# Summing of messages in a graph network: wide compare, eight row buffers, two load queues

## What was changed

`segment_sums(k, 1)` becomes `sum_messages(k)`. The subtraction and the four one-hots of a group become one instruction over 128x512 elements. The row buffers go from 4 to 8, and the loads from one group ahead to six; SyncE issues those of even groups, ScalarE those of odd ones. One-hots keep 4 buffers but are made two groups ahead of the sum, where it was one.

```diff
-        segment_sums(k, 1)
+        sum_messages(k)
```

More of the change, by code:

```diff
@@ L1306, in segment_sums, with _, load, one_hot @@
         per_slot(k.since, k.pool_done, 16 * KG, 0)
+def sum_messages(k):
+    nc, o = k.nc, 1
+    LOAD, HOT, SUM, ADD = 6, 2, 1, 0
+    S, H = 2 * U, U
+    stages = Stages(k, dict(onehot_ready=HOT, summed=SUM, added=ADD, kept=ADD))
+    onehot_ready, summed, added, kept = stages.sems
+    wait, start = stages.wait, stages.start
+    loads_in = k.loads_in
+    s_load = [k.since(x) for x in loads_in]
+    with ExitStack() as own:
+        rows, hot = k.sb(own, "m_rows", [P, S, KG, MW]), k.sb(own, "m_hot", [P, H, KG, P])
+        cur = k.sb(own, "m_cur", [P, U, D])
+        spread = [P, KG, P]
+        with nc.Block() as block:
+            @block.sync
+            def _(sp):
+                now = Counts(sp)
+                def load(g, a):
+                    if a % 2 == 0:
+                        wait(sp, now, summed, g, a, S)
+                        e0 = first_edge(sp, k, o, g + a)
+                        sp.dma_start(rows[:, a % S, :, :].rearrange("p q c -> p (q c)"),
+                                     k.mrec[bass.ds(e0, GE), :].rearrange("(p q) c -> p (q c)", q=KG)).then_inc(loads_in[a % S], 16)
+                skewed(sp, (LOAD, load), counts=now, turn=S)
+                for u in range(S):
+                    sp.wait_ge(loads_in[u], s_load[u] + len(range(u, NG + LOAD, S)) * 16)
+            @block.vector
+            def _(dve):
+                now = Counts(dve)
+                k.link(dve, nc.vector.memset(cur[:, :, :], 0.0))
+                k.link(dve, nc.vector.memset(k.acc[:, :, :], 0.0))
+                start(dve, onehot_ready, added)
+                def one_hot(g, a):
+                    u = a % S
+                    dve.wait_ge(loads_in[u], now(g, s_load[u] + 16 * (a // S + 1), 16 // S))
[4 more added lines that the diff above has]
+                        .then_inc(onehot_ready, 1)
+                def add(g, a):
+                    u = a % U
+                    wait(dve, now, summed, g, a)
+                    wait(dve, now, added, g, a, 1)
+                    wait(dve, now, kept, g, a, U)
+                    nc.vector.scalar_tensor_tensor(cur[:, u, :], cur[:, (u - 1) % U, :], k.gsame[o][:, bass.ds(g + a, 1)],
+                                                   k.psum[a % 2][:, 0:D], ALU.mult, ALU.add).then_inc(added, 1)
+                skewed(dve, (HOT, one_hot), (ADD, add), counts=now, turn=S)
+            @block.scalar
+            def _(act):
+                now = Counts(act)
+                start(act, kept)
+                def keep(g, a):
+                    wait(act, now, added, g, a)
+                    act.sem_inc(k.loading, 1)
+                    wait(act, now, kept, g, a, 1)
+                    act.sem_inc(k.loading, 1)
+                    w = window(act, k, o, g + a)
+                    nc.scalar.activation(k.acc[:, w, 0:D], cur[:, a % U, :].unsqueeze(1), ACT.Copy).then_inc(kept, 1)
+                def load(g, a):
+                    if a % 2:
+                        wait(act, now, summed, g, a, S)
[3 more added lines that the diff above has]
+                skewed(act, (LOAD, load), (ADD, keep), counts=now, turn=S)
+            @block.tensor
+            def _(pe):
+                now = Counts(pe)
+                start(pe, summed)
+                def total(g, a):
+                    u = a % S
+                    wait(pe, now, onehot_ready, g, a)
+                    wait(pe, now, added, g, a, 2)
+                    for q in range(KG):
+                        last = nc.tensor.matmul(k.psum[a % 2][:, 0:D], hot[:, a % H, q, :], rows[:, u, q, 0:D],
+                                                start=q == 0, stop=q == KG - 1)
+                    last.then_inc(summed, 1)
+                skewed(pe, (SUM, total), counts=now, turn=S)
+    for u in range(S):
+        k.since.passed(16 * len(range(u, NG + LOAD, S)), loads_in[u])
```

## The computation

```python
x_ij = x[idx_j] * W_ij                                           # 200000 x 128 messages
out = jax.ops.segment_sum(x_ij, idx_i, num_segments=N_ATOMS)     # 6250 x 128 sums
```

## The kernel as it stood

| what | us |
| --- | --- |
| time, median of 3 (10696.42 to 10699.24) | 10697.26 |
| the profiled execution's own time | 10699.23 |
| its span | 10697.5 |
| the stage of the change, first to last of its TensorE instructions | 4948.8 to 5631.0 |

### Its profile

How to read it: one execution, slowest core, us unless ns; L and a number is a source line. 1 busy time by engine, 2 the same in 40 slices (tenths; PEclk the granted TensorE clock), 3 DMA queues, 4 the chain that set the end, 5 groups by cost and what they waited for, 6 DMA issues and landing times. The chain is left out here.

```text
span 10697.5 us, 246299 instructions
## 1 busy us (share of the span) xinstructions
PE 6820.1 (64%) x56215; PEld 5318.5 (50%) x56216; DVE 7982.2 (75%) x31391; ACT 4853.1 (45%) x9638; POOL 6811.6 (64%) x7104
## 2 busy tenths in 40 slices
PE   0222222224888888886776777777772888888885
PEld 0222222223555555555665666666661666666663
DVE  7444444445888888887887999999987888888874
ACT  3000000003777777773225777777762444444431
POOL 0777777773777777773002777777761777777772
PEclk9999999998988888888998999999996999999996
DMA  3333333344222222223661222222252333223345
GB/s 120 81 80 80 80 80 80 80 77 41 62 60 60 58 58 58 58 56 90 175 176 46 67 67 67 65 66 66 66 59 27 67 67 67 67 67 67 68 63 40
DMA packets 1038732, 770.62 MB, mean 72 GB/s; under 512 B 698525, under 2 KB 868862, under 8 KB 1038293
## 3 DMA queue, kind: packets, MB, share of 16 engines
q0 software_dynamic: 254976, 513.00, 21.0%
q1 hardware_dynamic: 783701, 257.02, 11.0%
HBM read 584.14 MB, written 155.84 MB: 69 GB/s over the span
## 5 line engine op out<-in xcount | busy, mean ns | idle before, releaser
L1596 POOL DMA_INDIRECT a_far<-node_table,a_rows x1784 | 1684.2, 944 | 1474.0 <-DMA a_rows<-edge_records 898.3
L1834 POOL DMA_INDIRECT r_far<-node_table,r_rows x1784 | 1695.5, 950 | 791.6 <-issue 538.5
L1384 POOL DMA_INDIRECT message_records<-f_msg,f_index x1760 | 1748.1, 993 | 669.1 <-issue 524.0
L1212 POOL DMA_INDIRECT sum_far<-split_table,sum_rows x1760 | 1667.5, 947 | 667.7 <-issue 629.8
L1297 PE MATMUL banks<-sum_far,sum_hot 128*128 128x128 bf16 x5280 | 635.2, 309 | 1708.3 <-DMA sum_far<-split_table,sum_rows 1708.3
L1279 ACT ACTIVATE acc<-sum_cur 128x128 f32 x880 | 272.2, 309 | 2753.1 <-DVE sum_cur L1241 2418.0
L1297 PEld LDWEIGHTS banks<-sum_far,sum_hot 128*128 128x128 bf16 x5280 | 527.8, 142 | 1815.7 <-issue 875.0
L1241 DVE SCALAR_TENSOR_TENSOR sum_cur<-sum_cur,gsame,banks 128x128 f32<-128x128 f32 x880 | 304.0, 345 | 1254.5 <-PE banks L1297 1252.8
L1963 PE MATMUL banks<-near,r_hot_t 128*128 x5328 | 677.1, 227 | 146.7 <-DVE r_kind_t L1863 126.2
L1233 DVE TENSOR_SCALAR sum_hot<-iota_b,sum_rel 128x128 bf16<-128x128 bf16 (+1 forms) x3528 | 718.0, 275 | 31.3
L1523 PE MATMUL banks<-near,f_hot_t 128*128 x5292 | 494.7, 246 | 385.6 <-ACT f_hot_t L1459 342.3
(11 more groups left out here) (341 smaller groups left out, 19126.6 us busy)
## 6 DMA issues: line engine op xcount, KB each, us to landing
sum_rows<-message_records SPq DMA_DIRECT2D x441, 264.0 KB, 2.8
acc<-a_cur SPq DMA_DIRECT2D x440, 65.0 KB
acc<-r_cur SPq DMA_DIRECT2D x440, 65.0 KB
a_far<-node_table,a_rows POOLq DMA_INDIRECT x1784
r_far<-node_table,r_rows POOLq DMA_INDIRECT x1784
sum_far<-split_table,sum_rows POOLq DMA_INDIRECT x1760
message_records<-f_msg,f_index POOLq DMA_INDIRECT x1760
f_attr<-edge_attributes SPq DMA_DIRECT2D x447, 40.0 KB
```

Source lines behind the costliest of these rows:

```text
L1212: pool.indirect_dma_start(far[:, u, q, :], None, k.table3[:, :], bass.IndirectOffsetOnAxis(ap=rows[:, u, q, C_SRC:C_SRC + 1].bitcast(I32), ...
L1384: pool.indirect_dma_start(k.mrec[:, :], bass.IndirectOffsetOnAxis(ap=index[:, u, q:q + 1], axis=0), msg[:, u, q, :], None, bounds_check=ED ...
L1596: pool.indirect_dma_start(far[:, u, q, 0:D], None, k.table[:, :], bass.IndirectOffsetOnAxis(ap=rows[:, u, q, C_SRC:C_SRC + 1].bitcast(I32) ...
L1834: pool.indirect_dma_start(far[:, u, q, 0:D], None, k.table[:, :], bass.IndirectOffsetOnAxis(ap=rows[:, u, q, M_DST - M_SRC:M_DST - M_SRC + ...
```

## On the chip

The edit hardly moved the run time (+0.44%).

The changed kernel takes 10,743.48 us (median of 8, 10,736.88 to 10,749.72) against 10,696.63 us for the kernel before in the same comparison: ratio 1.0044, 95% interval 1.0033 to 1.0055. It is slower by 47 us. The profiled execution has a span of 10,741.9 us, 44 us more than the span before.

What follows compares the result with a forecast made beforehand. With VectorE's bound removed, ScalarE's sequencer was taken to bound the message stage: 3.2 us per two groups, about 220 x 3.25 = 715 us, 33 us longer, a little less at its edges. Predicted 10,725 us, range 10,600 to 10,775.

Steps and rivals of the forecast that it cites:

- ScalarE's chain: Message stage: ScalarE's semaphores, window register load, copy and every second load issue, 3.2 us per two groups, 1.62 a group.
- VectorE bounds it, and the change takes that bound away.: Message stage: VectorE's instructions sum to 1.45 of 1.55 us a group; the wide compare leaves it needing 1.03 us.
- Loading six groups ahead removes the wait for rows.: Message stage: VectorE's largest idle piece, 44.6 us waiting for row loads, disappears with the earlier loads.
- ScalarE's pair costs 3.2 us, the stage 715 us.: Message stage: two groups cost ScalarE 1.15 + 0.9 + 0.36 + 0.8 us; the stage becomes 33 us longer.
- A little less at its edges.: Edges of the message stage: the kernel grows a little less than the stage's 33 us.
- TensorE at most 1.17 us, the DMA engines about 1.03 us a group.: Message stage: estimated needs of TensorE (513.4/440) and of the DMA engines (176 GB/s at a share of 0.67).
- The way to the other side: Message stage: ScalarE's latencies vanish when it never waits; pair 2.6 us, stage 572 us, kernel about 10,587 us.
- The rival after the result: Message stage, posed with the experiments: row transfers themselves are slow or crowd each other; SyncE-only loads leave it within 20 us of 720.

## Looking back

### Why the prediction was right

The forecast was 10,725 us, slower than the 10,697 us of before, in a range of 10,600 to 10,775 and with a chance of 0.53 for slower. It came out at 10,743.5 us, and the mechanism was the forecast one. The range reaches to both sides of before, so the time alone says little; the price of ScalarE's chain is what was tested.

**The main cause.** The change put the issue of every second row load on ScalarE, whose sequencer needs 1.11 us from one copy of the running sum to the next, window lookup included, even with no load between them. With a load added it needs 3.20 to 3.46 us for two groups, 1.64 us each (720.5/440), more than the 1.55 us of before, and its copies never catch up with the additions. With all loads issued by SyncE and nothing else altered, the changed kernel took 10,612.9 us, 0.9909 of before instead of 1.0044. With the loads left on ScalarE and the window lookup taken out instead, it took 10,499.9 us. Either way of unloading that one sequencer turns the loss into a gain.

**"VectorE bounds it, and the change takes that bound away."** The second count is right, the first only in part. The forecast had summed VectorE's groups to 1.45 us of 1.55 us a group; as its instructions overlap, it was really busy for 1.37 us (177.1 of 200 us), and it waited for rows in about 170 of the 440 groups, 44.6 us in all. With the wide compare put alone into the kernel before, the stage fell by only 32 us, from 682 to 650, so the next limit, with waits for rows, stood close behind. After the change VectorE was busy 117.9 of 200 us. The wide compare was priced at 685 ns from a row of the same operation and width; it took 749 ns, which cost nothing, since VectorE idled 292 us in front of it. That its saving is hidden was shown by giving it back: with the five small instructions in the changed kernel the ratio was 1.0042 and the stage 721 us, the same.

**"Loading six groups ahead removes the wait for rows."** It did not: VectorE's waits for row loads grew from 44.6 to 262.9 us. SyncE's loads did come early, but those of ScalarE are six groups ahead of its own copies, which lag four groups behind, and the one-hots are made two groups ahead. That these waits follow from ScalarE's pace and don't add to it is why the sum came out all the same.

**"ScalarE's pair costs 3.2 us, the stage 715 us."** Measured 3.20 us within a turn of the loop, 3.28 us on average, stage 720.5 us. The terms, which add up to 3.2 us, were 1.15 us for the lookup and issue of a load, 0.9 us to the first copy, and 0.36 + 0.8 = 1.16 us to the second. The trace has 0.77 us from the second copy to the issue and 0.35 us for the issue itself, 1.12 us; then 0.97 us to the first copy and 1.11 us to the second. The one thing left out was the turn of the loop every eight groups, whose pair is 0.26 us longer. The lookup's load of a register is 278 ns by its own row, and 0.63 us pass from its start to the copy that uses it (5201.24 to 5201.87 in the kernel before). The Trainium skill, "DMA: Bandwidth & Descriptors", section "Latency and other measured facts", gives a floor of about 600 ns for a tensor_load. The row here is less than half of that, and the register arithmetic behind it starts 0.31 us after the load's start; the measurement decides.

**"A little less at its edges."** Wrong in sign: the forecast took off some 5 us (33 us for the stage, 28 us for the kernel), and 5 us came on. TensorE's first instruction behind the stage, before and after:

```profile
L860 PE MATMUL banks<-ident,acc x49: 272/273/421, 5633.4 to 5653.2; 128*128 128x128 f32 x49
L860 PE MATMUL banks<-ident,acc x49: 272/273/448, 5677.3 to 5696.5; 128*128 128x128 f32 x49
```

The next stage starts 7.3 us after the last matmul started (5670.0 to 5677.3), where it was 2.4 us before (5631.0 to 5633.4). ScalarE, some groups behind, ends its last copy at 5675.5, and SyncE waits at the end of the block for six groups of loads that nobody uses, the last of which ScalarE issued at 5673.87. With the 38 us of the stage and 1 us of a later start these 5 us make up 44 us, all of what the profiled span grew. Behind it, unchanged stages differ by a few us in both directions (TensorE in the attention stage 3.4 us more, the part behind the last layer 4.8 us less); they differ as much among the other runs, so no cause is read from them.

**"TensorE at most 1.17 us, the DMA engines about 1.03 us a group."** Fair as estimates; neither was reached in the changed kernel. Without the window lookup the stage ran at 463.5/440 = 1.05 us a group with the DMA engines at 258 GB/s and a share of 0.86, and TensorE 96% busy.

**The way to the other side** was that ScalarE's chain might hold latencies that vanish once it never waits, 2.6 us a pair. They don't: the copies lag four groups behind, so that nothing they need from another engine is missing, and the pair still takes 3.20 us, as the start times in the kernel before add up to. The rival after the result, that the transfers are slow (263 us of VectorE's idle time are put down to row loads), fell: with SyncE as the only issuer the same bytes went at 206 GB/s instead of 164, and with two queues and no lookup at 258.

### What to carry to other kernels

A queue on a second engine costs that engine's sequencer the register load, address arithmetic and issue of every DMA, about 1.1 us here for a row of 0.34 us; the busy rows show none of it. Before moving issues, lay out the start-to-start times of all that the engine does per group, waits for its own last result included, and compare with the pace wanted. And a wait for a DMA is first checked against the time of its issue: a load that lands 2.9 us after an issue that came late needs an earlier issue, not bandwidth. The lead counts from the slowest engine that issues, less what the consumer may run ahead.

### What the runs showed of the hardware

- The starts of VectorE's instructions lie closer than their durations: the compare of 749 ns is followed by the addition after 0.66 us, the addition of 0.34 us by the next compare after 0.26 us (5203.40, 5204.06, 5204.32). So the two fit in 0.92 us, not in the 1.09 us that the durations add up to, and the version without the lookup ran at 1.05 us a group.
- Two hardware queues, SyncE's and ScalarE's, together moved 258 GB/s at a DMA share of 0.86 with the same row loads that one queue, held by its sequencer, moved at 206. The issue with its lookup takes 1.25 us of SyncE a load, and the transfer of its 270,336 bytes 1.05 us at 258 GB/s. The Trainium skill, "DMA: Bandwidth & Descriptors", section "Issuing engines are not separate DMA queues", says that issuing from several engines saves only sequencer time, "usually small relative to the DMA itself". The first half is not contradicted by a run here, and none tests it by itself. The second doesn't hold for this loop, once the lookup that the issue needs is counted.
- The turn of a loop of eight groups cost SyncE about 0.4 us on one of its steps (1.63 us from 5204.45 to 5206.08, instead of 1.25), in the changed kernel with all loads issued by SyncE.
